# A two-layer graph kernel in five stages: the receiver blocks sorted by their number of edges, the middle stage moved into the first gather, the first stage cut to normalising beside setup

## The chip, the cores and the metric

One core of a Trainium2 chip runs the whole kernel. The metric is the time of one execution on the device in microseconds. A change of about 0.3% (15 us) can be told from none.

## What is computed

`x` holds 12,500 nodes of 256 float32 values. 200,000 edges `src -> dst` are sorted by `dst`; receivers are drawn as 12500 u^2, so low-numbered nodes have many edges and high-numbered ones few. Cut to what matters:

```python
h = relu(layernorm(x))
mean = segment_sum(h[src], dst) / max(count, 1)
x = x + concat(h, mean) @ W_left + b_left + h @ W_right          # layer 0
h = relu(layernorm(x))
r = h @ W.T + b
h = r / max(norm(r), 1e-12) * sigmoid(h @ mag_w.T + mag_b) * 1.5
scores = (h @ a_s)[src] + (h @ a_t)[dst]
w = softmax of scores over the edges of one receiver
z = expmap0(h + segment_sum(h[src] * w, dst))                    # tanh(|u|) u / |u|, cut at 0.95
x = x + z                                                        # layer 1
```

## The kernel before, in words

Nodes are cut into 98 blocks of 128 receivers. The sum over edges is a product: a *visit* takes 128 consecutive edges and one block, POOL gathers the 128 sender rows by an indirect DMA, PE multiplies them with a 128 x 128 one-hot matrix of receivers (two instructions for each float32 product, one for a transpose), and VectorE (DVE) adds the result to the block's 257 columns in the SBUF tensor `acc`, whose last column counts edges. Because a tile of 128 edges may straddle blocks, there are up to 1563 + 97 = 1660 visits, padded here to 1664, in 104 groups of 16 (`GV`). Four groups have a slot in `ring` (`SLOTS`).

The program is a row of `nc.Block()`s; within one, each engine has its own instruction stream, and between two all engines meet.

1. *Setup* (lines 200 to 484): edge lists are padded in DRAM, the rows of each visit are found, and index, location, offset and softmax tables of all visits are written to DRAM.
2. *First stage* (`project`, line 518, and the block at 553): in groups of 7 blocks, `x` is loaded (L565, L569, L572), normalised (L488, L623), transposed (L532), projected with the half of `W_left` that belongs to the mean (L541), and written to `table0` (L580); the transposed hidden rows go to `hidden0` (L577). Projecting ahead of the gather makes each gathered row already a projected one. POOL clears `acc` beside it (L557).
3. *Gather 0* (block at 703): `gathers` on POOL (L680), one-hots on DVE (L776), products on PE (L744), adds on DVE (L770). Beside it, for one block in each of the first 98 groups, `hT` and `x` are loaded (L718, L720), PE makes the product with the node's own weights (L750), DVE adds it to `x` and the bias (L782, L787), and ScalarE (ACT) stores it to `base0` (L729).
4. *Between the gathers* (blocks at 803 and 859): counts and the place of each receiver's last edge; then the *middle stage* for all 98 blocks, which adds the mean, normalises, projects with `w1` and writes `mid` and `table1`.
5. *Gather 1* (block at 1067): the same loop with softmax weights. ACT makes one-hots in two steps (L1170, L1177), DVE scales and adds (L1285). The softmax steps of group g + 1 run between the visits of group g, so a group is consumed only when the next one has landed.
6. *Final stage* (block at 1345): in 14 groups of 7 blocks, `table1` and `mid` are loaded, the largest score of each receiver is gathered (L1377, POOL), and `out` is written.

The order of work around the gathers is set by POOL's loop:

```python
for k in range(SLOTS):
    pool.wait_ge(s_go, 1)
    pool.wait_ge(s_free[k], q)
    pool.wait_ge(s_idx[k], q)
    for i in range(GV):
        pool.indirect_dma_start(rows[:, k, i * ROW:(i + 1) * ROW], None, table, ...)
```

A slot is free when DVE has added the group's last visit. Visits follow the edge list, so blocks are filled in order 0 to 97, and block 0 alone has some 158 tiles.

Of the kernel before, what the change touches and what calls it, by code (L numbers as in the profile page):

```python
# [3 lines left out]
def build_program(nc, x, src, dst, w_left, b_left, w_right, w_att, b_att, mag_w, mag_b, attn_w, out):  # L20
# [6 lines left out]
    AX = mybir.AxisListType.X  # L27

    P = 128
# [5 lines left out]
    GV = 16  # L35
    SLOTS = 4
    VISITS = -(-(TILES + BLOCKS - 1) // (GV * SLOTS)) * GV * SLOTS
    GROUPS = VISITS // GV
    ROUNDS = GROUPS // SLOTS
    VC = VISITS // P  # L40
    EDGE_ROWS = 1 + VISITS
    NO_NODE = 20000
    ROW = D + 4
# [3 lines left out]
    assert VISITS % P == 0 and BLOCKS % 2 == 0 and D == 2 * P  # L47
    assert NO_NODE - P * (BLOCKS - 1) >= P

    def dram(name, shape, dt=fp32):  # L50
        return nc.dram_tensor(name, shape, dt).ap()

    dst_rows = dram("dst_rows", (EDGE_ROWS, P), i32)
    src_rows = dram("src_rows", (EDGE_ROWS, P), i32)
    visit_src = dram("visit_src", (P, VISITS), i32)
    visit_loc = dram("visit_loc", (P, VISITS))
    visit_off = dram("visit_off", (1, VISITS), i32)
    visit_node = dram("visit_node", (2, P, VISITS))
    visit_pen = dram("visit_pen", (VISITS, 2 * P + 1))
    visit_link = dram("visit_link", (2, VISITS))  # L60
    visit_max = dram("visit_max", (VISITS + GV, P))
    table0 = dram("table0", (BLOCKS * P, ROW))
    table1 = dram("table1", (BLOCKS * P, ROW))

    hidden0 = dram("hidden0", (P, BLOCKS, D))
    base0 = dram("base0", (P, BLOCKS, D))
    mid = dram("mid", (P, BLOCKS, D))

    ctx = ExitStack()
    with ctx:  # L70
# [7 lines left out]
        ring = sb("ring", [P, SLOTS * GV * ROW])  # L78
        rows = ring[:, :].rearrange("p (s c) -> p s c", s=SLOTS)
        assert SLOTS * GV * ROW >= 10 * VISITS  # L80

        def tmp(i, dt=None):
            t = ring[:, i * VISITS:(i + 1) * VISITS]
            return t.bitcast(dt) if dt is not None else t

# [4 lines left out]
        pidx = sb("pidx", [P, 1])  # L90
        pidx_i = sb("pidx_i", [P, 1], i32)
        w0 = sb("w0", [P, 2, 2 * D])
        wr = sb("wr", [P, 2, D])

        w1 = sb("w1", [P, 2, D + 3])
        wraw = sb("wraw", [P, 2, D])
        b0_bc = sb("b0_bc", [P, D])
        b1_bc = sb("b1_bc", [P, D])
        attn_bc = sb("attn_bc", [P, 2 * D])
        attn_col = sb("attn_col", [P, 2, 2])  # L100
        biases = sb("biases", [P, 2])
        recv = sb("recv", [P, BLOCKS])
        last_edge = sb("last_edge", [P, BLOCKS], i32)
        nul = sb("nul", [1, 2])
        nmagb = sb("nmagb", [P, 1])
        eps = sb("eps", [P, 1])


        NG = 7
        NGROUPS = BLOCKS // NG  # L110
        assert BLOCKS % (2 * NG) == 0
        cursor = [0]

        def in_ring(width):
            at = cursor[0]
            cursor[0] += NG * width
            assert cursor[0] <= SLOTS * GV * ROW
            return ring[:, at:at + NG * width].rearrange("p (j c) -> p j c", j=NG)

        xg = [in_ring(D) for _ in range(2)]  # L120
        hg = [in_ring(D) for _ in range(2)]
        tg = [in_ring(D) for _ in range(2)]
        yg = [in_ring(ROW) for _ in range(2)]
        zg = tg
        bg = in_ring(D)
        stat = [sb(f"stat{k}", [P, NG, 2]) for k in range(2)]
        rstd = [sb(f"rstd{k}", [P, NG]) for k in range(2)]
        shift = [sb(f"shift{k}", [P, NG]) for k in range(2)]
        bn6 = [sb(f"bn6{k}", [P, 6]) for k in range(2)]
        xt = [sb(f"xt{k}", [P, D]) for k in range(2)]  # L130
        hT = [sb(f"hT{k}", [P, 2, P]) for k in range(2)]
        zt = [sb(f"zt{k}", [P, D]) for k in range(2)]
        junk = sb("junk", [P, D])

# [10 lines left out]
        class Chain:  # L145
# [10 lines left out]
            def mark(self, ins):  # L156

                ins.then_inc(self.sem, 1)
                self.count += 1
# [1323 lines left out]
```

## Time and profile before

| | |
|---|---|
| median of 3 runs | 4871.03 us (4864.39 to 4878.14) |
| the profiled execution | 4877.94 us, its span 4875.9 us |
| busy: PE, DVE, ACT, POOL | 61%, 52%, 33%, 69% of the span |
| granted TensorE clock, mean | 0.753 |
| DMA | 619 MB, 127 GB/s over the span |

Busy shares are averages over stages with different limits; what a stage is worth is read from its own stretch. POOL's share counts the instruction that starts an indirect DMA, not the transfer. The granted clock is a share of 2.4 GHz; it takes two levels, 0.50 (1.2 GHz) and 1.00.

### The profile page before, as it was taken

The page shows a single profiled execution, that of the slowest core. Times are in us where ns is not written, and L with a number is a line of the kernel's source. Part 1 is how long each engine was busy: PE and PEld are TensorE (multiplying, and loading weights), DVE is VectorE, ACT ScalarE, POOL GpSimd, SP SyncE. Part 2 cuts the span into 40 slices and gives each one's busy share as a digit, 9 for nine tenths or more (in the row PEclk, how much of TensorE's full clock was granted, in tenths as well). Part 3 has the DMA queues.
Part 4 walks back from the last instruction along what each step waited for, and adds up shares of the span by engine and source line. Part 5 has one row for each costly group of instructions (what it writes and reads, how often), then busy time and mean ns, then how long its engine had stood idle before and what let it go on. Part 6 is the DMA issues. An engine that isn't in the chain of part 4 may idle for free. (4 is left out here: it accounts for less than half of the span.)

```text
span 4875.9 us, 67177 instructions
## 1 busy us (share of the span) xinstructions
PE 2974.4 (61%) x9454; PEld 1946.6 (40%) x9454; DVE 2536.8 (52%) x8343; ACT 1621.6 (33%) x4809; POOL 3351.1 (69%) x3479
## 2 busy tenths in 40 slices
PE   1755555555555555555574777777777777767750
PEld 1633343343333333333353444444444444444430
DVE  4645555555555555555573444444444444444458
ACT  0510000000000000000174666666666666666655
POOL 2157777777777777777325777777777777777755
PEclk6877777777777777777786777777777777777775
DMA  2754444444444444444463444444444444444438
GB/s 76 257 153 127 127 127 127 126 127 127 127 127 129 128 127 127 126 127 116 114 217 109 111 110 110 110 111 110 110 110 110 110 110 110 110 110 111 110 104 263
DMA packets 391864, 619.25 MB, mean 127 GB/s; under 512 B 159291, under 2 KB 278473, under 8 KB 391404
## 3 DMA queue, kind: packets, MB, share of 16 engines
q0 software_dynamic: 163712, 445.00, 34.6%
q1 hardware_dynamic: 207740, 155.33, 10.9%
q10 hardware_dynamic: 19984, 15.30, 1.0%
q14 instruction: 415, 3.40, 0.2%
q8 instruction: 13, 0.21, 0.0%
HBM read 531.79 MB, written 85.14 MB: 127 GB/s over the span
## 5 line engine op out<-in xcount | busy, mean ns | idle before, releaser
L680 POOL DMA_INDIRECT ring<-table,idx_st x3328 | 3159.6, 949 | 1157.2 <-issue 1014.0
L744 PE MATMUL bank<-ring,onehot 128*128 128x257 f32 x3328 | 1128.3, 483 | 916.7 <-DMA ring<-table,idx_st 823.0
L1129 PE MATMUL bank<-ring,onehot 128*128 128x257 f32 x3328 | 1326.7, 536 | 266.4 <-ACT onehot L1177 265.2
L744 PEld LDWEIGHTS bank<-ring,onehot 128*128 128x128 f32 x3328 | 728.2, 238 | 1300.7 <-issue 733.3
L770 DVE TENSOR_TENSOR acc<-acc,bank 128x257 f32 x1664 | 702.1, 422 | 867.6 <-PE bank L744 810.2
L1285 DVE SCALAR_TENSOR_TENSOR acc<-acc,fcol,bank 128x257 f32 x1664 | 801.8, 482 | 587.5 <-PE bank L1129 469.7
L1129 PEld LDWEIGHTS bank<-ring,onehot 128*128 128x128 f32 x3328 | 763.2, 257 | 592.5 <-ACT onehot L1177 333.6
L1177 ACT ACTIVATE onehot<-hT,wcol,nwcol 128x128 f32<-128x128 f32 x1664 | 804.7, 484 | 472.5 <-DVE acc L1285 425.4
L731 ACT ACTIVATE nul<-eps 1x1 f32<-1x1 f32 x98 | 19.8, 202 | 1974.5 <-DMA base<-zt 1974.5
L1170 ACT ACTIVATE hT<-iota,loc_st 128x128 f32<-128x128 f32 x1664 | 635.5, 388 | 81.1 <-issue 77.3
L776 DVE TENSOR_SCALAR onehot<-iota,loc_st 128x128 f32<-128x128 f32 x1664 | 497.3, 311 | 138.5 <-issue 130.5
L1214 DVE TENSOR_TENSOR_SCAN fwd<-pen_st,bank 16x128 f32<-16x128 f32 x104 | 42.4, 408 | 484.9 <-PE bank L1098 473.7
L1098 PE MATMUL bank<-ident,ring 128*16 128x128 f32 x104 | 38.4, 370 | 357.7 <-DMA ring<-table,idx_st 357.7
L1098 PEld LDWEIGHTS bank<-ident,ring 128*16 128x16 f32 x104 | 9.7, 93 | 415.2 <-issue 361.9
L954 POOL TENSOR_TENSOR ring<-ring,scale 128x1792 f32<-128x1792 f32 x14 | 44.5, 3178 | 177.1 <-DVE ring L928 177.1
L1377 POOL DMA_INDIRECT top<-visit_max,staged x98 | 98.2, 1002 | 61.5 <-DVE staged L1408 32.0
L541 PE MATMUL bank<-w,ring 128*128 128x256 f32 x392 | 103.8, 400 | 19.1 <-ACT ring L638 19.0
L750 PE MATMUL bank<-w,hT 128*128 128x256 f32 x392 | 100.6, 379 | 0.0
L541 PE MATMUL bank<-w,hT 128*128 128x259 f32 x224 | 71.6, 458 | 38.3 <-ACT hT L999 38.2
L532 PE MATMUL bank<-ident,ring 128*128 128x128 f32 x392 | 71.6, 290 | 25.4 <-ACT ring L989 14.9
L541 PEld LDWEIGHTS bank<-w,ring 128*128 128x128 f32 x392 | 70.4, 194 | 34.5 <-ACT ring L638 22.6
L488 DVE BATCH_NORM_STATS2 bn<-ring 128x6 f32<-128x256 f32 x196 | 80.6, 411 | 6.7 <-DMA ring<-in_x 5.7
(190 smaller groups left out, 1920.3 us busy)
## 6 DMA issues: line engine op xcount, KB each, us to landing
ring<-table,idx_st POOLq DMA_INDIRECT x3328, 2.8
table<-ring SPq DMA_DIRECT2D x28, 910.0 KB, 4.9
hidden<-ring SPq DMA_DIRECT2D x14, 896.0 KB, 4.3
hT<-hidden SPq DMA_DIRECT2D x98, 128.0 KB, 2.8
base<-zt ACTq DMA_DIRECT2D x98, 128.0 KB, 3.2
ring<-base SPq DMA_DIRECT2D x14, 896.0 KB, 5.8
mid<-ring SPq DMA_DIRECT2D x14, 896.0 KB, 7.5
ring<-table SPq DMA_DIRECT2D x14, 896.0 KB, 9.9
```

Source lines behind the costliest of these rows:

```text
L488: chain.step(nc.vector.bn_stats(bn6[j % 2][:, :], x_in))
L541: last = nc.tensor.matmul(psum[4 + j % 4][:, 0:weights.shape[2]], copied(k, j, h), weights[:, h, :], start=(h == 0), stop=(h == 1))
L680: pool.indirect_dma_start(rows[:, k, i * ROW:(i + 1) * ROW], None, table, bass.IndirectOffsetOnAxis(idx_st[k][:, i:i + 1], 0))\
L744: nc.tensor.matmul(psum[VB[i % VIS]][:, 0:ACW], onehot[i % 4][:, :], rows[:, k, i * ROW:i * ROW + ACW], start=True, stop=True).then_inc(s_ ...
L750: last = nc.tensor.matmul(psum[BB[k % 2]][:, 0:D], hT[k % 2][:, h, :], w0[:, h, D:2 * D], start=(h == 0), stop=(h == 1))
L770: nc.vector.tensor_tensor(at, at, psum[VB[i % VIS]][:, 0:ACW], ALU.add).then_inc(s_acc0, 1)
L776: nc.vector.tensor_scalar(onehot[i % 4][:, :], iota[:, :], loc_st[k][:, i:i + 1], None, ALU.is_equal).then_inc(s_hot0, 1)
L1129: nc.tensor.matmul(psum[VB[i % VIS]][:, 0:ACW], onehot[i % 4][:, :], rows[:, k, i * ROW:i * ROW + ACW], start=True, stop=True).then_inc(s_ ...
L1170: nc.scalar.activation(square[i % 4], iota[:, :], ACT.Square, bias=loc_st[k][:, i:i + 1], scale=-1.0).then_inc(s_sq1, 1)
L1177: nc.scalar.activation(onehot[(i - 1) % 4][:, :], square[(i - 1) % 4], ACT.Relu, bias=wcol[u][:, i - 1:i], scale=nwcol[u][:, i - 1:i]).the ...
L1285: nc.vector.scalar_tensor_tensor(at, at, fcol[u][:, i:i + 1], psum[VB[i % VIS]][:, 0:ACW], ALU.mult, ALU.add).then_inc(s_acc1, 1)
L1377: pool.indirect_dma_start(top[k][:, j:j + 1], None, column, bass.IndirectOffsetOnAxis(staged[k][:, j:j + 1], 0))\
```

## The change

**What it does.** (1) Visits are numbered in another order: blocks 0 to 96 ascending by their number of edges, the last block last. Setup finds each block's edge count by a search over `dst`, ranks the blocks, and keeps the order in `block_of`. Group size is 17, and there are 98 groups, the last of 11 visits: 1660 visits. The k smallest blocks of 97 have at most k/97 of the edges, so block of rank k is complete when group k + 2 begins (`LAG`, checked by an assertion). (2) The middle stage of the block of rank k runs inside groups k + 2 and k + 3 of gather 0: count and mean, product with `w_agg` and `w_own`, `mid`, layer norm, product with `w1`, norms, `table1`. Three blocks remain behind the last group. (3) The first stage no longer projects. It loads `x`, normalises it and stores it to `table0`, and runs between the steps of setup. `hidden0` and `base0` are gone. (4) All stages up to gather 1 are one `nc.Block()`, so engines do not meet between them; semaphores order them (`stored_first`, `stored_middle`). (5) Rows of `table0` have 256 values instead of 260, those of `table1` 258; `mid` is stored by node (rows of 1 KB) instead of by partition (7 KB for 7 blocks).

The diff rewrites most of the file; cut to its core:

```diff
-    GV = 16
+    GV = 17
+    GROUPS = BLOCKS
+    LAST_VISITS = VISITS - (GROUPS - 1) * GV
+    LAG = 2
+    for k in range(BLOCKS - 1):
+        assert (k + 1) * E // ((BLOCKS - 1) * P) + k + 1 <= GV * (k + LAG)
...
+    CP, CK = 125, 5
+    CR = N // CP
+    CHUNKS = CR // CK
+    XB = 6
...
-    table0 = dram("table0", (BLOCKS * P, ROW))
-    mid = dram("mid", (P, BLOCKS, D))
+    table0 = dram("table0", (N, D))
+    mid = dram("mid", (BLOCKS * P, D))
...
+        x_chunks = x.rearrange("(p r) c -> p r c", p=CP)
+        h_chunks = table0.rearrange("(p r) c -> p r c", p=CP)
...
+            def load(c):                                            # SP
+                if c >= XB:
+                    sp.wait_ge(s_ps[c % XB], (c // XB) * 16)
+                sp.dma_start(xbuf[c % XB], x_chunks[:, c * CK:(c + 1) * CK, :]).then_inc(s_xl[c % XB], 16)
...
+            def store(c):                                           # ACT
+                act.wait_ge(s_h, CK * (c + 1))
+                act.dma_start(h_chunks[:, c * CK:(c + 1) * CK, :], xbuf[c % XB]).then_inc(s_ps[c % XB], 16)
+
+            for c in range(CHUNKS + 2):
+                if c < CHUNKS:
+                    deviations(c)
+                if c >= 2:
+                    store(c - 2)
+                if 1 <= c <= CHUNKS:
+                    normal(c - 1)
...
+            constants(); rows_ahead(); search_row()                 # DVE, steps of setup between chunks
+            chunk(0); block_ends(); chunk(1); ranks(); chunk(2); visit_steps()
+            chunk(3); visit_rows(); chunk(4); layer_weights(); offsets()
...
+            own.step(nc.vector.memset(acc[:, 0:ACC_USED], 0.0))
...
+            def group(r, k, g):                                     # PE, gather 0
+                n = visits_of(g)
+                a, b = rank(r, k, LAG), rank(r, k, LAG + 1)
+                pe.wait_ge(s_rows0[k], r * (GV * 16) + n * 16)
+                for i in range(n):
+                    pe.wait_ge(s_hot0, g * GV + (i + 1))
+                    pe.wait_ge(s_acc0, g * GV + (i + 1))
+                    nc.tensor.matmul(...)
+                    if i == 0 and there(b):
+                        transpose_b(*b)
+                    if i == 2 and there(a):
+                        transpose_a(*a)
+                    if i == 4 and there(b):
+                        multiply_b(*b)
+                    if i == 6 and there(a):
+                        multiply_a(*a)
...
+                    if i == 8 and there(b):                         # DVE, same group
+                        guard_b(*b)
+                    if i == 9 and there(a):
+                        middle(*a)
+                    if i == 10 and there(a):
+                        statistics(*a)
+                    if i == 11 and there(b):
+                        scale_b(*b)
+                    if i == 12 and there(a):
+                        shift_a(*a)
...
+                pool_setup(pool)
+                stored_first(pool)
+                gathers(pool, table0, D, s_free0, s_idx0, s_rows0)
+                stored_middle(pool)
+                gathers(pool, table1, RW, s_free1, s_idx1, s_rows1)
```

**Where instructions move.** SP in the first stage, before (`ring` holds the buffers of `x`; one group of 7 blocks):

```order
L565 DMA ring<-in_x 128x4x256 [waits s_h]
L569 DMA ring<-in_x 128x2x256 [waits s_h]
L572 DMA ring<-in_x 128x256
L577 DMA hidden<-ring 128x1792 [waits s_hTc]
L580 DMA table<-ring 128x7x260 [waits s_y]
```

and now (`x2` and `x4` are repeats; `s_ps` counts a buffer's stores):

```order
L306 DMA ring<-in_x 125x1280 x2
L299 DMA src_pad<-in_src 16x12500
L299 DMA dst_pad<-in_dst 16x12500
L317 DMA src_pad<-acc 1x128 [waits s_fill]
L318 DMA src_pad<-acc 8x128
L317 DMA dst_pad<-acc 1x128
L318 DMA dst_pad<-acc 8x128
L306 DMA ring<-in_x 125x1280 x4
L306 DMA ring<-in_x 125x1280 [waits s_ps0]
L306 DMA ring<-in_x 125x1280 [waits s_ps1]
```

Three loads and two stores per seven blocks became one load of 125 x 1280 values per chunk, the store being issued by ACT; from the seventh load on, each waits for the store of the chunk that had its buffer.

PE in gather 0, before, around the ninth visit of a group:

```order
L744 MATMUL bank<-ring,onehot 128x257 [waits s_acc0,s_hot0]
L747 REGISTER_ALU
L748 REGISTER_ALU [waits s_hid0]
L750 MATMUL bank<-w,hT 128x256 [waits s_b0]
L750 MATMUL bank<-w,hT 128x256
L742 REGISTER_ALU
L744 MATMUL bank<-ring,onehot 128x257 [waits s_acc0,s_hot0]
```

and now, from a group's first visit (`work` holds the block's rows; L912 and L914, two products each, follow the last row, then ten visits):

```order
L940 MATMUL bank<-ring,onehot 128x257 [waits s_acc0,s_hot0,s_rows00]
L920 MATMUL bank<-ident,work 128x128 [waits s_h1]
L920 MATMUL bank<-ident,work 128x128
L940 MATMUL bank<-ring,onehot 128x257 [waits s_acc0,s_hot0] x2
L900 MATMUL bank<-ident,work 128x128 [waits s_in0,s_m]
L900 MATMUL bank<-ident,work 128x128
L902 MATMUL bank<-ident,work 128x128 x2
L940 MATMUL bank<-ring,onehot 128x257 [waits s_acc0,s_hot0] x2
L928 MATMUL bank<-b_row,ones 128x259 [waits s_yb,s_cb]
L930 MATMUL bank<-w,work 128x259 x2
L940 MATMUL bank<-ring,onehot 128x257 [waits s_acc0,s_hot0] x2
L910 MATMUL bank<-b_row,ones 128x256 [waits s_mid,s_ca]
```

Two products of the block's own rows became six transposes and eight products, and each set waits for ACT.

POOL between the gathers, before:

```order
L954 TENSOR_TENSOR ring<-ring,scale 128x7x256 [waits s_sc2]
L953 REGISTER_ALU
L954 TENSOR_TENSOR ring<-ring,scale 128x7x256 [waits s_sc2]
L176 REGISTER_ALU
L176 COMPARE_AND_BRANCH
L859 UNCONDITIONAL_BRANCH
L1068 UNCONDITIONAL_BRANCH [waits barrier_Pool_Activation_PE_DVE_SP_gather]
L674 UNCONDITIONAL_BRANCH
L680 DMA ring<-table,idx_st 128x260 [waits s_idx10,s_free10,s_go1]
```

and now:

```order
L740 DMA ring<-table,idx_st 128x256 [waits s_idx00,s_free00]
L740 DMA ring<-table,idx_st 128x256 x16
L740 DMA ring<-table,idx_st 128x256 [waits s_idx01,s_free01]
L740 DMA ring<-table,idx_st 128x256 x10
L743 UNCONDITIONAL_BRANCH [waits s_tst1,s_mst1,s_mst0,s_tst0]
L740 DMA ring<-table,idx_st 128x258 [waits s_idx10,s_free10,s_blocks]
L740 DMA ring<-table,idx_st 128x258 x16
```

The scaling of the middle stage and the meetings of all engines are gone from between the last gather of `table0` and the first of `table1`; what is left is the wait for the stores of `table1` and `mid` (`s_tst`, `s_mst`).

## Rows read from the trace of the kernel before

**Rows 1.** windows by stage; us, busy us per engine (count), granted clock, DMA share, GB/s

```profile
0.00:127.70 127.70, 21.52 (x82) 15.34 (x82) 53.55 (x70) 0.00 (x0) 27.64 (x38) 0.65 0.25 79
127.70:283.70 156.00, 119.72 (x588) 96.16 (x588) 92.25 (x406) 87.08 (x225) 21.09 (x1) 0.93 0.73 249
283.70:2390.00 2106.30, 1196.93 (x3720) 802.64 (x3720) 1106.92 (x3524) 19.81 (x98) 1581.79 (x1664) 0.76 0.47 125
2390.00:2602.00 212.00, 136.20 (x592) 104.55 (x592) 149.43 (x699) 134.43 (x463) 44.48 (x14) 0.84 0.58 183
2602.00:4717.00 2115.00, 1499.99 (x4472) 927.96 (x4472) 1017.14 (x3224) 1294.93 (x3744) 1577.82 (x1664) 0.75 0.42 109
4717.00:4875.90 158.90, 0.00 (x0) 0.00 (x0) 117.45 (x421) 85.37 (x279) 98.24 (x98) 0.51 0.83 243
```

**Rows 2.** record of line 680 in each gather: duration, first and last start, idle before it

```profile
L680 POOL DMA_INDIRECT ring<-table,idx_st x1664: 942/949/1197, 283.8 to 2371.6; - x185
  issue: 507.0, 1663
...
L680 POOL DMA_INDIRECT ring<-table,idx_st x1664: 942/949/1108, 2602.2 to 4686.2; - x185
```

**Rows 3.** timeline of one group in gather 0: start, us, engine, line

```profile
1008.87 7.00 PE L744 MATMUL bank<-ring,onehot 128*128 128x257 f32 x18 [7.84 <-DMA ring<-table,idx_st]
...
1015.70 1.03 PE L750 MATMUL bank<-w,hT 128*128 128x256 f32 x4
...
1020.66 0.70 PE L744 MATMUL bank<-ring,onehot 128*128 128x257 f32 x2 [0.42 <-DVE onehot L776]
...
1021.98 0.42 DVE L770 TENSOR_TENSOR acc<-acc,bank 128x257 f32 x1 [0.41 <-DVE acc L770]
```

**Rows 4.** windows around and in that group, columns as in rows 1

```profile
1003.00:1008.80 5.80, 0.00 (x0) 0.00 (x0) 0.00 (x0) 0.20 (x1) 4.28 (x6) 0.57 0.51 142
...
1011.00:1013.00 2.00, 2.00 (x6) 1.54 (x6) 1.57 (x5) 0.00 (x0) 1.70 (x2) 0.50 0.45 119
...
1014.50:1016.00 1.50, 1.49 (x8) 1.01 (x7) 1.44 (x5) 0.00 (x0) 1.09 (x2) 1.00 0.36 89
```

**Rows 5.** first stage: timeline of PE at full clock, groups of VectorE by form

```profile
206.57 2.75 PE L541 MATMUL bank<-w,ring 128*128 128x256 f32 x12
...
209.17 0.82 PE L532 MATMUL bank<-ident,ring 128*128 128x128 f32 x6
...
L488 DVE BATCH_NORM_STATS2 bn<-ring 128x6 f32<-128x256 f32 x98 | 40.7, 416 | 6.7 <-DMA ring<-in_x 5.7 <-issue 0.9
...
L606 DVE SCALAR_TENSOR_TENSOR shift<-stat,rstd 128x7 f32<-128x7 f32 x14 | 2.3, 167 | 4.5 <-ACT rstd L496 4.5
```

**Rows 6.** windows with much DMA traffic, columns as in rows 1

```profile
122.00:123.00 1.00, 0.00 (x0) 0.00 (x0) 0.00 (x0) 0.00 (x0) 0.00 (x0) 0.50 1.02 419
...
170.00:200.00 30.00, 25.98 (x134) 21.01 (x133) 20.64 (x92) 18.40 (x49) 0.00 (x0) 1.00 0.85 297
...
4797.00:4865.00 68.00, 0.00 (x0) 0.00 (x0) 58.12 (x208) 44.97 (x143) 38.30 (x39) 0.50 0.94 274
```

**Rows 7.** DMA view of 124.0 to 125.5 us

```profile
DMA packets 16, 0.01 MB, mean 9 GB/s; under 512 B 14, under 2 KB 14, under 8 KB 16
```

**Rows 8.** timeline at gather 0's end, PE

```profile
2377.49 8.87 PE L744 MATMUL bank<-ring,onehot 128*128 128x257 f32 x24 [12.25 <-DMA ring<-table,idx_st]
```

**Rows 9.** DMA issues: KB each, median us to landing

```profile
base<-zt ACTq DMA_DIRECT2D x98, 128.0 KB, 3.2
...
ring<-table SPq DMA_DIRECT2D x14, 896.0 KB, 9.9
ring<-mid SPq DMA_DIRECT2D x14, 896.0 KB, 7.5
```

**Rows 10.** timeline at gather 1's end, PE

```profile
4691.32 0.39 PE L1098 MATMUL bank<-ident,ring 128*16 128x128 f32 x1 [6.44 <-DMA ring<-table,idx_st]
```

**Rows 11.** timeline, POOL's clear of acc

```profile
127.71 21.09 POOL L557 MEMSET acc<- 128x25186 f32 x1 [4.14 <-POOLq L453]
```

More of the change, by code:

```diff
@@ new lines, in build_program @@
+        s_sh = sem("s_sh")
+        s_h = sem("s_h")
+        s_blocks = sem("s_blocks")
+        s_to_pe = sem("s_to_pe")
+        s_from_pe = sem("s_from_pe")
+        TO_PE = {"rows ahead": 1, "block ends": 2, "ranks": 3, "visit steps": 4, "acc offsets": 5, "senders": 6,
+                 "receivers": 7, "visits ahead": 8, "runs": 9}
+        FROM_PE = {"rows ahead": 1, "block sizes": 2, "order": 3, "visits": 4, "weights": 6, "acc offsets": 7, "senders": 8,
+                   "receivers": 12, "visits ahead": 16, "runs": 17}
@@ new lines, in later, with banks, block_number, stored_first @@
+        def later(m):
+            return not isinstance(m, int) or m > 0
+        def banks(k):
+            return (0, 1, 2, 7) if is_last(k) else (3, 4, 5, 6)
+        def block_number(eng, k):
+            if is_last(k):
+                return LAST
+            return nc.s_assert_within(eng.value_load(block_of[0:1, bass.ds(k, 1)]), 0, LAST - 1,
+                                      skip_runtime_bounds_check_because="setup ranks blocks 0 to BLOCKS - 2 here")
+        def stored_first(eng):
+            for c in range(XB):
+                eng.wait_ge(s_ps[c], len(range(c, CHUNKS, XB)) * 16)
@@ new lines, in block_offset, with in_groups @@
+        def block_offset(dve, k, i):
+            return nc.s_assert_within(dve.value_load(off_st[k][0:1, i:i + 1]), 0, (BLOCKS - 1) * ACW,
+                                      skip_runtime_bounds_check_because="setup counts blocks 0 to BLOCKS - 1")
+        def in_groups(eng, group, first=0):
+            for r in range(first):
+                for k in range(SLOTS):
+                    group(r, k, r * SLOTS + k)
+            with eng.Fori(first, FULL) as r:
+                for k in range(SLOTS):
+                    group(r, k, r * SLOTS + k)
+            for g in range(FULL * SLOTS, GROUPS):
+                group(FULL, g - FULL * SLOTS, g)
@@ L1312, in build_program, with small @@
+        sat = [0]
+        def small(width):
+            t = work[:, sat[0]:sat[0] + width]
+            sat[0] += 8
+            return t
         s_hl = [sem(f"s_hl{k}") for k in range(2)]
```

2153 lines of the change are left out of this document (1116 added, 1037 removed).

## Prediction

> **What bounds the kernel now.** I read the windows by stage first [rows 1]: two gathers of 2106 and 2115 us hold 87% of the span; setup (127.7 us), first projection (156), middle (212) and final stage (158.9) share the rest. POOL leads in the gathers: 1664 indirect transfers each, and in the record of that line [rows 2] 1663 idle gaps with no releaser, 507 us in all, 0.30 us each. POOL never waits for a free slot or an index. From the first start to the last is 2087.8 us in gather 0 and 2084.0 in gather 1: 1.2555 and 1.2531 us a visit. The consumers idle: in one group [rows 3] PE starts at 1008.87 after waiting 7.84 us for rows, and the last accumulate ends at 1022.40, 13.5 us of a 20.1 us period. The granted clock in that group [rows 4] is 0.50 at 1011 and 1.00 from 1014.5; while PE idles between groups it falls (the stretch before this group averages 0.57). So time goes only where POOL is not gathering: ahead of gather 0 (283.8 us), between the gathers (last start 2371.6 to first 2602.2: 230.6) and behind (4686.2 to 4875.9: 189.7).
>
> **Gather 0.** 1660 visits: 1659 x 1.2555 = 2082.9 us, if consumers keep up with 17 visits in 21.3 us. A group now also carries one block's middle. PE gains 8 products of 256 columns, 16 instructions, less the 4 it loses, and 6 transposes. At full clock 12 such instructions take 2.75 us and 6 transposes 0.82 [rows 5]: 3.7 + 0.8 - 1.03 [rows 3] = +3.5 us. DVE gains an add at 0.42, a statistic (0.41 and about 0.25 behind it), and ten small operations at 0.17 [rows 5], against two adds at 0.42 removed: +2.0, with hand-offs +2.3. ACT gains some 3 us of work and four DMA issues; it had 20 us of this stage's 2106 [rows 1], and its loads run a group ahead. The base is 13.5 x 17/16 = 14.3. If PE's part hides behind DVE the group takes 16.6 us, if nothing does 20.1. Both fit in 21.3, and a shorter idle keeps the clock up. I take POOL's pace. The order of the blocks costs nothing: a visit costs the same for any block, and a block's middle, two groups behind, finds its adds done.
>
> **Gather 1**: 1659 x 1.2531 = 2078.9. Rows shrink from 1040 to 1032 bytes; POOL's time is per instruction.
>
> **Between the gathers.** The projection of 98 blocks is gone. The last rows land 5.9 us after the last start [rows 2, 8], but group 96 landed 10 us before that start and needs 16.6 to 20.1, so group 97 begins about 8 us behind it. Its 11 visits cost 12.5 x 11/16 = 8.6 (16 visits from 2377.5 [rows 8] to 2390) plus 5.8 for the middle in it: L + 22. Then the two last blocks go alone through some 18 dependent steps. At full clock PE has 16 products (2 x 3.7) and 12 transposes (1.6), 9 us; DVE and ACT have about 8, hand-offs 2 to 3: I take 20, from 14 to 30 (PE at half clock). Their stores land in about 3.2, as 128 KB does now [rows 9], so gather 1 starts about **46 us** after gather 0's last start (38 to 58) instead of 230.6.
>
> **Behind gather 1.** A group is consumed only when the next one has landed. From the landing at 4691.3 [rows 10] to 4717, 25.7 us hold 32 visits; now 28, of which five fewer at about 0.63 and one more at 0.87: -2.3. `mid` changes layout: pieces of 7 KB become 1 KB. The loop runs with the DMA engines 0.94 busy [rows 6]. Of two equal 896 KB loads, 7 KB pieces land in 7.5 us and 1 KB pieces in 9.9 [rows 9]. Between 0 and 14 x 2.4 = 33 us I take +6, near the low end, since landing times overlap. 189.7 - 2.3 + 6 = **193.4** (187 to 220). The Trainium skill, "DMA: Bandwidth & Descriptors", section Specifications, has pieces of 512 bytes already at line rate; by it the 6 would be 0. The two landing times, 7.5 and 9.9 us, speak against it.
>
> **Ahead of gather 0.** This is where the prediction is made. Work first: DVE's 100 statistics at about 0.53 us are 53 us, and its setup, now leaner, is below the 53.6 it has today [rows 1]; with ACT's 100 normalisations in the loop, engines alone would allow a first gather at about 118 us. But the stage moves 12,500 rows of 1 KB in and out again, 25.6 MB, and POOL waits for every store. The order of instructions shows each of these 40 transfers as 125 rows of 5 KB. A DMA is dealt out by its outer rows and not by bytes: in the 1.5 us in which the two single-row writes of `visit_link` drain (6.5 KB each) there are 16 packets, 14 of them under 512 bytes [rows 7]: each row went as one packet, so to one engine, though sixteen were free. Today's large transfers have 128, 84, 64 or 56 outer rows; 16 or 14 equal shares fit each. 125 has no equal shares up to 16 other than 5. If shares must be equal, **5 of 16 DMA engines** carry the whole stage, and loads and stores use the same five. The rate of one engine is 297 / (16 x 0.85) = 21.8 GB/s in the first stage and 419 / (16 x 1.02) = 25.7 with 6.5 KB pieces [rows 6]. With 5 KB pieces I take 24: 25.6 MB over 120 GB/s is 213 us (199 to 235). Other setup traffic: today's loads each engine for 0.25 x 127.7 = 32 us [rows 1]; tables that are gone or come later leave about 10. Start 3, last landing 4, gaps 6: first gather at **236 us** (213 to 258), with six buffers in flight to keep the five busy. The Trainium skill, "DMA: Bandwidth & Descriptors", section "Why a DMA increments its semaphore by 16 and not by 1", states this: the count is the largest number up to 16 that divides the outer size of both sides. By it the sum has 236 here, and without it 118. No row shows a transfer of 125 rows. Behind the start, DVE clears 16,449 columns of `acc`: by the 21.09 us for 25,186 [rows 11] 13.8 us, hidden, since the first group needs 17 x 1.26 + 3 = 24 us to land.
>
> **Sum.** 236 + 2082.9 + 46 + 2078.9 + 193.4 = 4637 us of span. The profiled execution has 2.0 us around its span (4877.94 against 4875.9) and lies 6.9 above the median of the runs, so against 4871.03 I predict **4632 us**, -4.9%.
>
> **Rivals.**
> 1. *All sixteen engines take part* (125 rows dealt 7 or 8 to each). The first gather starts at about 118 us: 4632 - 118 = **4514**. For it: nothing in the rows excludes uneven shares. Against: the outer sizes of every transfer seen fit equal shares, so nothing shows uneven ones either.
> 2. *PE becomes the bound of gather 0, and the kernel is slower.* If the granted clock stayed at 0.50 through the group, a product would take 4 x 0.229 = 0.92 us and a transpose 0.27: 17 x 0.92 + 8 x 0.92 + 6 x 0.27 = 24.6 us against 21.3. 98 x 3.3 = +323: **4955**. It decides from 23.8 us a group, where the loss eats the 239 gained. For it: half of every group runs at 0.50 today [rows 4], and DVE and PE now wait for ACT at seven points of the group, all in order. Against: more work leaves less idle, and at full clock it is at most 20.1.
> 3. *The middle fits only just*: with stalls a group takes 22.3 us, POOL waits for slots: 98 x 1.0 = +98, **4730**.
> 4. *The change doesn't do what it says*: blocks not complete when their middle is due, so that `count` waits. The rule in the code (edges of the k smallest blocks end by group k + 2) excludes it, and waiting would only move work to the tail; I fold it into 3.
>
> **How the numbers follow.** A measurement of this kernel tells about 0.3% (15 us) from no change. Forecast 0.86, sixteen engines 0.06, PE-bound and slower 0.04, just fitting 0.04. I lean on equal shares this much because the smallest case, one row, already goes whole to one engine. The forecast's own bounds are 213 to 258 (first start), 38 to 58 (between), 187 to 220 (end), and some us for POOL's pitch beside more DMA traffic: 4588 to 4684 holds nine tenths of it, so about 0.8 of all; 4514 and 4730 are the part left out. Faster 0.95, same 0.01, slower 0.04.
>
> **What would show it.** In the stage ahead of gather 0 the DMA share should be near 0.3 at 110 to 130 GB/s, with DVE waiting for the loads of x from the third chunk on, and a 640 KB load landing in 10 us or more; sixteen engines would show 250 GB/s or more. POOL's first gather should start at 213 to 258 and its gaps in both gathers stay at 0.30 us with no releaser. In gather 0, PE should start a group after an idle of 1 to 5 us and the granted clock should average above today's 0.76. About 46 us between the gathers, and 187 to 200 behind. Wrong would be: POOL waiting for DVE's slots, a first gather before 200 us, or a tail of more than 60.

## The result, and the profile after

The changed kernel takes 4690.0 us (median of 4 runs, 4686.85 to 4695.75) against 4871.8 before (median of 4; the 4871.03 above is of the first three), a ratio of 0.963 (95% interval 0.961 to 0.965). The forecast was 4632, its range 4588 to 4684: the direction held, the size did not, and the time lies above the range. The profiled execution has a span of 4693.9 us. By stage (windows of the kernel after, the columns of [rows 1]; the borders are POOL's first and last gathers):

```profile
0.00:220.20 220.20, 20.41 (x94) 18.09 (x94) 84.48 (x409) 62.64 (x142) 35.60 (x40) 0.72 0.40 153
220.20:2331.50 2111.30, 1564.61 (x5258) 1013.22 (x5258) 1218.26 (x4515) 368.61 (x1105) 1571.95 (x1659) 0.82 0.46 127
2331.50:2432.80 101.30, 72.06 (x222) 46.26 (x222) 44.96 (x190) 22.49 (x71) 0.98 (x2) 0.71 0.10 30
2432.80:4508.60 2075.80, 1443.77 (x4319) 902.80 (x4319) 994.48 (x3077) 1252.72 (x3640) 1570.39 (x1660) 0.77 0.42 109
4508.60:4693.90 185.30, 23.13 (x80) 11.62 (x79) 135.36 (x474) 109.58 (x351) 99.05 (x99) 0.59 0.72 210
```

The sum stage by stage, from the windows above and the terms of the prediction, in us:

| | before | forecast | after | after less forecast |
|---|---|---|---|---|
| ahead of gather 0 | 283.8 | 236 | 220.2 | -15.8 |
| gather 0, first to last start | 2087.8 | 2082.9 | 2111.3 | +28.4 |
| between the gathers | 230.6 | 46 | 101.3 | +55.3 |
| gather 1, first to last start | 2084.0 | 2078.9 | 2075.8 | -3.1 |
| behind | 189.7 | 193.4 | 185.3 | -8.1 |

So 56.7 us too little, though three quarters of the saving came, and the part where I thought the risk lay, the first stage, came out better. The whole of the loss, 83.7 us, is in gather 0 and directly behind it; the other stages came out 27 us better than forecast and hide a part of it.

**POOL does wait in gather 0.** The record of its line (duration, first and last start, idle before it):

```profile
L740 POOL DMA_INDIRECT ring<-table,idx_st x1660: 940/946/1018, 220.2 to 2331.5; - x185
  issue: 650.3, 1641
  DMA idx_st<-visit_src: 38.3, 19
```

Of the 650.3 us, 149.2 lie ahead of the first transfer; the other 501.1 are 0.31 us for each, as before. The 38.3 us are new: before, POOL waited for `idx_st` only at the gather's start. Without them it ran 9.9 us ahead of the 2082.9 forecast. SP loads a group's indices when VectorE (DVE) has freed the slot, so a wait for `idx_st` is a wait for DVE. POOL's waits over 1 us come only from 1413 us on. The waits on the other engines from 300 to 2300 us (us in total, times, longest):

```profile
PE bank L940 <- DVE onehot L1031: 479.4, 504, 5.8
DVE rcnt L971 <- issue: 78.1, 21, 4.3
POOL ring L740 <- DMA idx_st<-visit_src: 38.3, 19, 4.8
```

PE waited 8 us for rows in each group before [rows 3]; now it waits for DVE's one-hots. And DVE has 78.1 us in 21 stretches with no releaser. They stand where its loop over four groups turns back (timeline; L971 is its first instruction in a group):

```profile
1117.04 0.42 DVE L1021 TENSOR_TENSOR acc<-acc,bank 128x257 f32 x1 [0.43 <-PE bank L940]
...
1120.76 0.15 DVE L971 TENSOR_SCALAR rcnt<-acc 128x1 f32 x1 [3.30 <-issue]
...
1121.40 1.22 PE L940 MATMUL bank<-ring,onehot 128*128 128x257 f32 x2 [4.57 <-DVE onehot L1031]
```

DVE stands 3.3 us here (4.3 at most, 3.7 in the mean), and PE comes back after 4.6 us of idling with two instructions in 1.22 us, where 0.70 is the time at full clock. The windows of the four groups around this turn, from one L971 to the next:

```profile
1097.72:1120.76 23.04, 15.26 (x56) 10.01 (x56) 12.97 (x48) 4.00 (x12) 17.43 (x19) 0.92 0.47 128
1120.76:1144.06 23.30, 18.71 (x56) 12.16 (x56) 12.73 (x49) 4.00 (x12) 17.58 (x19) 0.72 0.45 130
1144.06:1165.63 21.57, 16.86 (x56) 10.99 (x56) 12.66 (x49) 4.00 (x12) 16.32 (x18) 0.83 0.48 127
1165.63:1185.83 20.20, 15.21 (x56) 9.75 (x56) 13.04 (x49) 4.00 (x12) 15.32 (x17) 0.92 0.46 133
```

At a granted clock of 0.92 a group takes 20.2 us. The group that ends with the turn takes 23.0, the next, with the clock at 0.72, takes 23.3, and the one behind it 21.6. The four take 88.1 us. Over 20 turns the means by place are much the same: 24.5 us with the turn in it, then 22.7, 20.9 and 20.5, together 88.7. From the 1st to the 96th of these instructions (276.5 to 2379.4) a group takes 22.1 us; POOL asks for 17 x 1.251 = 21.3. A turn alone would fit: 4 x 20.2 + 3.7 = 84.5 us against 85.1 for POOL. With what follows it, it doesn't. The consumers fall behind until all four slots are full, POOL waits, and at its last start (2331.5) PE still has 60.7 us of visits ahead of it.

**The first stage** did what the prediction said. Its steady part in windows, and DVE's start of two successive chunks:

```profile
100.00:120.00 20.00, 0.00 (x0) 0.00 (x0) 5.51 (x34) 6.88 (x17) 0.00 (x0) 0.50 0.32 132
120.00:140.00 20.00, 3.03 (x13) 2.63 (x13) 10.06 (x38) 6.83 (x16) 0.00 (x0) 0.50 0.32 133
```

```profile
114.71 0.43 DVE L461 BATCH_NORM_STATS2 bn<-ring 125x6 f32<-125x256 f32 x1 [6.83 <-DMA ring<-in_x]
...
124.37 0.43 DVE L461 BATCH_NORM_STATS2 bn<-ring 125x6 f32<-125x256 f32 x1 [6.83 <-DMA ring<-in_x]
```

A DMA share of 0.32 at 132 to 133 GB/s: 5 of 16 is 0.3125, and each of five engines moves 26.5 GB/s. A chunk (1.28 MB in and out) takes 9.66 us and DVE waits 6.8 of them for `x`.

### The profile page after: what moved, and what is told of

The parts are those of the page before. It is cut to its first block and busy times, and to the rows that moved or that the text cites. A ratio compares the mean times of both kernels' runs of the same rounds, so it can differ in the third digit from the quotient of the medians.

```text
span 4693.9 us, 69009 instructions
## 1 busy us (share of the span) xinstructions
PE 3124.0 (67%) x9972; PEld 1992.0 (42%) x9972; DVE 2477.5 (53%) x8664; ACT 1816.0 (39%) x5309; POOL 3278.0 (70%) x3457
## 5 line engine op out<-in xcount | busy, mean ns | idle before, releaser
L940 PEld LDWEIGHTS bank<-ring,onehot 128*128 128x128 f32 x3320 | 690.9, 231 | 1001.5 <-DVE onehot L1031 801.4
L1256 ACT ACTIVATE onehot<-work,wcol,nwcol 128x128 f32<-128x128 f32 x1660 | 801.7, 483 | 550.2 <-DVE acc L1364 528.1
L1200 PEld LDWEIGHTS bank<-ring,onehot 128*128 128x128 f32 x3320 | 756.8, 254 | 523.1 <-ACT onehot L1256 338.5
L1249 ACT ACTIVATE work<-iota,loc_st 128x128 f32<-128x128 f32 x1660 | 634.2, 388 | 14.7 <-ACT nwcol L1240 0.2
L807 ACT ACTIVATE work<-acc,rcnt 128x256 f32 x98 | 49.7, 508 | 612.3 <-DVE rcnt L974 610.2
L845 ACT ACTIVATE work<-bank,scale 128x256 f32<-128x256 f32 x98 | 46.4, 474 | 526.6 <-DVE work L1014 526.0
L1544 POOL DMA_INDIRECT work<-visit_max,work x98 | 98.2, 1002 | 58.4 <-DVE work L1575 28.8
L833 ACT ACTIVATE work<-bank 128x256 f32<-128x256 f32 x98 | 37.6, 383 | 224.8 <-PE bank L930 224.8
L811 ACT ACTIVATE work<-bank 128x512 f32<-128x512 f32 x98 | 58.5, 597 | 159.6 <-PE bank L902 159.6
L930 PE MATMUL bank<-w,work 128*128 128x259 f32 x392 | 113.9, 413 | 0.0
L912 PE MATMUL bank<-w_agg,work 128*128 128x256 f32 x392 | 112.7, 410 | 0.0
L914 PE MATMUL bank<-w_own,work 128*128 128x256 f32 x392 | 102.4, 384 | 0.0
L461 DVE BATCH_NORM_STATS2 bn<-ring 125x6 f32<-125x256 f32 x100 | 40.1, 401 | 101.5 <-DMA ring<-in_x 101.5
```

Of the source, the lines that this page charges most:

```text
L912: nc.tensor.matmul(to, tT[q][:, h * P:(h + 1) * P], w_agg[:, h, :], start=False, stop=False)
L914: last = nc.tensor.matmul(to, tT[q][:, D + h * P:D + (h + 1) * P], w_own[:, h, :], start=False, stop=(h == 1))
L930: last = nc.tensor.matmul(to, h1T[q][:, h * P:(h + 1) * P], w1[:, h, :], start=False, stop=(h == 1))
L940: nc.tensor.matmul(psum[VB[(k + i) % VIS]][:, 0:ACW], onehot[(k + i) % 4][:, :], rows[:, k, i * RW:i * RW + ACW], start=True, stop=True).t ...
L1200: nc.tensor.matmul(psum[VB[(k + i) % VIS]][:, 0:ACW], onehot[(k + i) % 4][:, :], rows[:, k, i * RW:i * RW + ACW], start=True, stop=True).t ...
L1249: nc.scalar.activation(square[(k + i) % 4], iota[:, :], ACT.Square, bias=loc_st[k][:, i:i + 1], scale=-1.0).then_inc(s_sq1, 1)
```

## Experiments

The theory on record from here: (a) gather 0 is now set by DVE, PE and ScalarE (ACT), whose group of 20.1 us leaves 1.2 us of POOL's 21.3, and the turn of the loop, with the low clock that follows, takes more than that; (b) the first stage is held by five DMA engines; (c) the stretch behind gather 0 is long because the consumers are behind, and because PE runs the last blocks at half clock.

**1. Fewer turns.** Eight groups in one turn.

```diff
-            with eng.Fori(first, FULL) as r:
-                for k in range(SLOTS):
-                    group(r, k, r * SLOTS + k)
+            with eng.Fori(first // 2, FULL // 2) as q:
+                for u in range(2):
+                    for k in range(SLOTS):
+                        group(q * 2 + u, k, (q * 2 + u) * SLOTS + k)
```

> One turn of the loop holds eight groups instead of four in gather 0 on VectorE, TensorE and ScalarE (11 turns instead of 22), nothing else changes. Theory (VectorE stands 3.3 to 4.1 us at each turn of its loop and TensorE comes back at half clock, so four groups take 88.8 us where POOL wants 85.4): eight groups now take about 171 us against 170.7 for POOL; gather 0 from first to last start falls from 2111 to 2083 to 2095 us, the stretch to the next gather from 101 to 55 to 80, the whole to about 4640. Rival A (the middle stage's products and hand-offs alone are too long for a group): gather 0 stays at 2105 to 2115 and the stretch at about 100, the whole at 4690. Rival B (POOL waits for the loads of its index table): no change either.

Gather 0 took 2077.3 us, less than the 2083 to 2095 expected, and the stretch behind it 80.1; the two runs took 4639.2 and 4660.1, their median 4649.6 (the span of the profiled one is 4637.4). POOL has no wait for indices left, but PE's last visit still ends 40.1 us behind POOL's last start: the consumers only just fail to keep up. The ten turns cost 3.3 to 4.0 us each, 3.7 in the mean, so the price does not grow with the length of the body: it is a price for each turn. Rivals A and B are out.

**2. Which engine's turn.** Only DVE without a loop.

```diff
-            in_groups(dve, group, first=2)
+            in_groups(dve, group, first=FULL)
```

> VectorE's gather 0 is written out without a loop, all other engines keep theirs. Theory (it is VectorE's turn that counts): no idle stretch of over 3 us with no releaser on VectorE, four groups take about 81 to 85 us, gather 0 2083 to 2088 us, the stretch behind it 50 to 65, the whole 4610 to 4635. Rival C (every engine's turn counts, TensorE's and ScalarE's as much as VectorE's): at most a third of that, 4665 or more. Rival A: no change, 4690. If straight code has to be fetched at a price of its own, idle time with no releaser appears elsewhere on VectorE.

4620.0; gather 0 2075.6, again below the range expected, and behind it 60.1. The waits from 300 to 2250 us:

```profile
DVE acc L1022 <- PE bank L941: 603.9, 625, 5.4
PE bank L941 <- DMA ring<-table,idx_st: 116.4, 43, 5.8
DVE acc L1022 <- issue: 61.5, 271, 1.6
PEld bank L941 <- issue: 46.8, 17, 4.5
```

DVE no longer stands ahead of a group; it waits for PE, PE waits for rows in 43 groups, and POOL, which has no wait for indices, sets the pace. PE's loop is still there and PE stands 46.8 us in 17 stretches with no releaser, up to 4.5 us, yet this costs nothing. So taking away DVE's turns is enough to undo the loss. What PE's and ACT's alone would have done beside DVE's was not run.

What happens in such a stretch, the trace of the kernel after shows too. DMA packets have a kind, and those of kind `instruction` are by their name loads of code. In DVE's stretch before 1120.76 (the DMA view of 1117.4 to 1120.8) there is one:

```profile
q14 instruction: 1, 0.01, 0.6%
```

It starts 2.6 us before DVE's next instruction. The same holds for all 21 stretches from 300 to 2300 us: in each an instruction packet starts 2.6 to 2.9 us before DVE goes on. With 141 such packets in 2000 us, one in each of 21 stretches of 3.7 us is no chance. So DVE's stand at a turn goes with a load of code; the packet itself takes 0.3 us, and what fills the 2.3 us behind it the trace does not show.

**3. A shorter group, all turns left.** Six of the ten instructions of the block's first product go (what that leaves out of the result is in the expectation).

> Leaves out 6 of the 10 instructions of the middle stage's first product (both halves with w_agg and one half with w_own), so x after layer 0 lacks these terms; every wait and hand-off stays. Theory (a group's length of 20.05 us plus the turn of the loop is just above POOL's 21.34): TensorE's 6 instructions are 1.5 us and VectorE waits for most of it, so a group takes 18.6 to 19.2 and four take 83 to 85 with the turn; gather 0 falls to 2083 to 2090, the stretch behind it to 50 to 70, the whole to 4615 to 4640, although the turns are all there. Rival (the turn alone, whatever the group's length): gather 0 stays at 2105 or more.

4616.3; gather 0 2077.9, behind it 54.5. As the theory had it: turns cost nothing once a group is short enough, and the rival (the turn alone) is out. The group itself came out otherwise than expected: 20.1 to 20.9 us in the mean between turns, not 18.6 to 19.2. The windows from 400 to 2200 us, first of this run, then of the kernel after:

```profile
400.00:2200.00 1800.00, 1337.23 (x4222) 847.17 (x4220) 1081.27 (x4059) 337.93 (x1014) 1362.25 (x1438) 0.77 0.47 131
```

```profile
400.00:2200.00 1800.00, 1353.29 (x4558) 877.26 (x4558) 1042.07 (x3909) 325.13 (x976) 1341.91 (x1417) 0.83 0.46 128
```

A group has 50 instructions on PE instead of 56, but one takes 0.317 us (1337.23 / 4222) instead of 0.297, at a granted clock of 0.77 in place of 0.83: half of the work taken from a group came back as longer instructions, at the slower clock. That cost nothing here, as the group only had to keep up with POOL.

**4. The same turn in the kernel before.** Its trace has such rows too (timeline, DVE, and DVE's waits from 300 to 2300 us):

```profile
1025.90 0.48 DVE L776 TENSOR_SCALAR onehot<-iota,loc_st 128x128 f32<-128x128 f32 x2 [3.49 <-issue]
1028.98 0.39 DVE L776 TENSOR_SCALAR onehot<-iota,loc_st 128x128 f32<-128x128 f32 x1 [2.60 <-issue]
```

```profile
DVE acc L770 <- PE bank L744: 765.7, 473, 22.5
DVE onehot L776 <- issue: 130.5, 46, 4.3
```

> The kernel before, with VectorE's gather 0 written out without a loop, nothing else. Theory (the same turn of the loop stands in the trace of before, but lies under VectorE's wait for rows): the idle time with no releaser on VectorE goes, and the time stays, 4871 within 0.3%. Rival (a turn of a loop costs wherever it stands): 24 turns of about 3.5 us, up to 84 us less, 4790.

Ratio 1.000 (0.999 to 1.001), 4871.1 us (10 runs against 13 of the kernel before). The waits in the same stretch:

```profile
DVE acc L771 <- PE bank L745: 948.9, 524, 22.9
DVE acc L771 <- issue: 3.0, 9, 0.5
```

The 130.5 us without a releaser are gone but for 3.0, and DVE waits 183 us longer for PE instead, which waits for rows. That is what cover means: such turns, worth nothing before, cost 70 us when the group had grown. A turn of this loop was even longer: the 46 stretches come in 23 pairs, 5.7 us a turn, with one instruction packet in each stretch, 1.8 to 2.0 us before DVE goes on. The first of the two rows above is the next thing that DVE does behind the last row of [rows 3]: the group from which the prediction took its 13.5 us ends where a turn begins.

**5. Warm around the turn.** Spare products on PE, 6 behind the last visit of a turn and 3 ahead of the next.

```diff
+                if k == 0 and there(b):
+                    spare(3)
                 for i in range(n):
...
+                if k == SLOTS - 1 and there(b):
+                    spare(6)
```

> The changed kernel with its loops of four groups and its whole transfers, plus spare products on TensorE around each turn of the loop: 6 behind the last visit of a turn, 3 ahead of the first visit of the next. It splits the price of a turn in two. Theory: VectorE's 3.7 us without work stay, but the half clock behind it (23.3 and 21.6 us for the next two groups where 20.1 is the length at full clock) goes; four groups then take about 84 us, less than POOL's 85.4, so gather 0 goes to 2077 to 2085 and the stretch behind it to 55 to 70, the whole to 4615 to 4635, although every turn is still there. Rival (the clock plays no part, the turn delays all engines by itself): 2105 or more and 4690; if the spare products are still running when VectorE is back they cost time, and it is over 4700.

4670.2; gather 0 2093.4, behind it 98.6. That is a third of the gain that was expected, and between the theory's range and the rival's. The group behind a turn went from a mean of 22.7 us to 20.4, at a clock of 0.87 instead of 0.76. But the two behind it went from 20.9 and 20.5 to 21.0 and 21.7, at 0.83 and 0.80 instead of 0.86, and the one with the turn stays at 24.5. Four groups take 87.5 us instead of 88.7, not the 84 expected: the low clock mostly moved to later groups. How a turn's price divides between standing and clock over the whole stage is not settled by this run.

**6. The five engines.** Each transfer of the first stage in two, at row 112.

```diff
+    PARTS = ((0, 112), (112, CP))
...
-                sp.dma_start(xbuf[c % XB], x_chunks[:, c * CK:(c + 1) * CK, :]).then_inc(s_xl[c % XB], 16)
+                for a, b in PARTS:
+                    sp.dma_start(xbuf[c % XB][a:b], x_chunks[a:b, c * CK:(c + 1) * CK, :]).then_inc(s_xl[c % XB], 16)
```

(the stores and the counts that are waited for likewise)

> Each load of x and each store of table0 in the first stage is issued as two transfers, of rows 0 to 111 and of rows 112 to 124 of its 125 outer rows; bytes, pieces and buffers are the same. Theory (125 outer rows go to 5 of the 16 DMA engines): 112 rows go to 16 engines and 13 to 13, so a chunk's load and store take well under 9.65 us, VectorE and ScalarE set the stage and the first gather starts at 110 to 140 instead of 220; gather 0 itself stays at about 2111 and 101 behind; the whole about 4600. Rival (the stage is bound by its two queues, its six buffers or the memory): the first gather stays at 200 or later, and twice as many transfers make it no earlier.

4591.1: the first gather starts at 123.2 instead of 220.2, and in windows of the first stage all engines work:

```profile
60.00:80.00 20.00, 3.69 (x16) 3.29 (x17) 16.16 (x75) 12.88 (x30) 8.04 (x9) 1.00 1.01 310
80.00:100.00 20.00, 3.85 (x17) 3.03 (x15) 17.31 (x101) 12.38 (x29) 0.00 (x0) 1.00 0.94 285
```

Gather 0 stays slow (2099.0 and 96.2 behind it). DVE, busy 17.3 of 20 us in the second window, is the busiest engine of the stage now.

**7. Ten engines.** `CP, CK = 100, 5` in place of `125, 5`: 100 outer rows.

> The changed kernel with x and table0 moved as 100 outer rows of 5 KB in 25 chunks in place of 125 rows in 20 chunks; bytes are the same, and transfers are whole. Theory (equal shares by the largest divisor up to 16: 10 engines): the DMA share of the first stage rises from 0.32 to at most 0.63, the traffic of x takes about 97 us instead of 194, and with 125 statistics on VectorE in place of 100 the first gather starts at 125 to 150; the whole 4595 to 4620. Rival (only row counts that are a multiple of 16 get more than a few engines, or the stage is bound by something else): 200 or later.

4636.5, above the 4595 to 4620 expected; the first gather at 147.9, as expected. Windows while little but `x` moves:

```profile
80.00:100.00 20.00, 4.51 (x18) 3.69 (x18) 17.36 (x89) 12.52 (x30) 0.00 (x0) 1.00 0.60 215
100.00:120.00 20.00, 0.00 (x0) 0.00 (x0) 11.36 (x70) 13.28 (x31) 0.00 (x0) 1.00 0.63 231
```

0.60 and 0.63, where 10 of 16 is 0.625. 100 is no multiple of 16, so the rival falls. Gather 0 took 2127.6 us here and 99.0 behind it, 14 us more together than in the kernel after with the same code for the stage (and with row 112 split, 17 less); and so the whole missed its range. A part of the difference is in DVE's turns: the 21 take 85.6 us here, 78.1 in the kernel after and 74.6 with row 112 split. In 20 of them here an instruction packet starts 3.8 to 4.1 us before DVE goes on, ahead of the one that starts 2.6 to 2.9 us before. Why the rest of a stage bound by its consumers varies so between kernels stays open.

**8. The last blocks.** The kernel of point 2 with 12 spare products where PE waits for ACT's means behind the last visit.

```diff
             even, odd = TAIL_A
+            for i in range(WARM):
+                nc.tensor.matmul(psum[3][:, 0:D], ident[:, :], w_own[:, 0, :], start=True, stop=True)
             transpose_a(*even)
```

> The run with only VectorE written out (60.1 us between the gathers), plus 12 products without use on TensorE (24 instructions) just behind the last visit of gather 0, where it waits for ScalarE's means, into a bank that nobody reads. Theory (the last three blocks' middle takes 36.5 us instead of the 24 forecast because TensorE runs it at a granted clock of 0.50 after standing still): at full clock two products sets of 5.2 us become 2.7 and the last pair 3.3 becomes 1.8, so the stretch between the gathers falls to 50 to 54. Rival (the hand-offs between the engines set the length): it stays at 58 to 62, or grows by what the products push back.

4616.7, and 56.6 between the gathers: above the theory's 50 to 54, below the rival's 58 to 62. The last visit ended 1.7 us later here; from that end to the next gather it is 34.9 us against 40.1. PE in the kernel of point 2 (timeline):

```profile
2321.99 0.69 PE L901 MATMUL bank<-ident,work 128*128 128x128 f32 x2 [6.50 <-ACT work L808]
...
2325.47 2.08 PE L913 MATMUL bank<-w_agg,work 128*128 128x256 f32 x4
2327.33 1.91 PE L915 MATMUL bank<-w_own,work 128*128 128x256 f32 x4
...
2345.53 2.09 PE L931 MATMUL bank<-w,work 128*128 128x259 f32 x4
```

and here:

```profile
2319.76 5.34 PE L957 MATMUL bank<-w_own,ident 128*128 128x256 f32 x24
2326.42 0.44 PE L902 MATMUL bank<-ident,work 128*128 128x128 f32 x2 [1.31 <-ACT work L809]
...
2328.39 1.13 PE L914 MATMUL bank<-w_agg,work 128*128 128x256 f32 x4
2329.36 1.03 PE L916 MATMUL bank<-w_own,work 128*128 128x256 f32 x4
...
2344.37 2.10 PE L932 MATMUL bank<-w,work 128*128 128x259 f32 x4
```

Two products (four instructions) in 1.03 to 1.13 us instead of 1.91 to 2.08; the last set, after another wait for ACT, is again at half clock (2.10). So the low clock of the first part is worth 5 us of the 40, though the whole moved by no more than its uncertainty.

**9. Both cures, three engines or one.**

> Both cures together: transfers of the first stage split at row 112, and gather 0 written out without a loop on VectorE, TensorE and ScalarE. If the two causes are independent, first gather at 123, gather 0 2076 to 2083, 55 to 60 us behind it, gather 1 2076 to 2082, 185 at the end: 4520 to 4528. If the turns of TensorE and ScalarE still cost something in the run with only VectorE written out, this one is 3 to 15 us below its neighbour; if straight code on three engines disturbs their code loading, it is above it.

> As before this one, but only VectorE written out. Theory: POOL already sets the pace with VectorE's turns gone, so the same 4520 to 4530; TensorE's and ScalarE's turns are covered. Rival (each engine's turn counts): 4535 to 4560.

4527.1 (4520.3 to 4530.7) and 4531.5 (4530.3 to 4531.6, just above its range). Point 2 took 70.0 us from the changed kernel and point 6 98.9, together 168.9; both cures took 158.5 to 162.9. So the two causes add up within 10 us. The 4 us between the runs are 0.1%: whether the turns of PE and ACT cost anything can't be told. PE's stretches with no releaser at its visits (41.3 us, up to 4.3, from 300 to 2150 us) shrink to 13.7, none over 2.2, when PE is written out too. Gather 0 takes 2078 us in both, so there they were covered.

**10. With warm last blocks.** Written out on three engines, split, 12 + 4 + 4 spare products.

> Split transfers, gather 0 written out on three engines (4527 us), plus spare products on TensorE behind gather 0: 12 ahead of the last blocks' transposes and 4 more at each of the next two places where it waits for ScalarE. Theory (the clock is at half in the last blocks' middle): the stretch between the gathers falls from 56 to 48 to 52, the whole to 4518 to 4524. Rival (hand-offs set it): 55 to 58 between the gathers, 4525 to 4530.

4519.6 (4516.2 to 4522.0), ratio to before 0.928 (0.927 to 0.929): 3.6% below the changed kernel (4519.6 / 4690.0). From the last visit to the next gather 31.3 us against 37.6 in the first run of point 9, but the last visit ended 23.4 us after POOL's last start instead of 18.7, so the stretch was 54.7 against 56.3, above the 52 expected and just below the rival's range. The 7.5 us against point 9 are under 0.2%, too few to be told from none.

## Why the prediction was wrong, step by step

- **Gather 0's pace: the step that failed.** "Both fit in 21.3 ... I take POOL's pace." The shortest groups, at a clock of about 0.92, take 20.1 to 20.2 us between turns, where 16.6 to 20.1 was forecast: the end at which nothing hides. In such a group DVE, in order, waits for PE behind each set of products (1.2 and 1.8 us) and for ACT. That would still have fitted; point 2 shows it. What the sum put at nothing is the turn of the loop, 3.7 us on DVE in every fourth group, with the low clock behind it. Four groups then take 88.7 us where POOL takes 85.1. How the 8 us above four short groups divide is open: 3.7 is the turn, and point 5 ties the rest only in part to the clock behind it. The row was in the trace of before (130.5 us of DVE's idle time without a releaser); the prediction took the time in which PE waits for rows as room for all engines. Of the signs named as wrong, two came: POOL waits for slots, and the tail is more than 60 (101.3 between the gathers). Without the turn the kernel takes 4620 us, inside the range and 12 from the forecast; that close it is by luck, since a first stage, a gather 0 and an end that came out 16, 7 and 8 us short of the forecast make up for 14 more between the gathers.
- **Rival 3** had the right mechanism with the wrong cause (stalls in the middle stage), 22.3 us a group where 22.1 came, and a chance of 0.04. Its price of 98 us came as 67: 28.4 from first to last start and 38.7 in the end of gather 0 (PE's last visit ended 60.7 us behind the last start, forecast 22).
- **Rival 2**, slower by a low clock, has its mechanism seen in part (0.72 in the group behind a turn), but it never held a whole stage; the mean in gather 0 rose from 0.76 to 0.82, as forecast.
- **The last blocks**, 24 us forecast from the last visit to the next gather, took 40.5. The path is the one forecast; its size was not. The largest term is PE's: it is busy 21.6 us there, forecast 9 at full clock, because nearly all of it runs at half clock and a third block's second product is in it. The waits for ACT are 6.5 us for the means and twice 2.0. Spare products took back 5 us of the 16 in point 8, and 6 between two other kernels in point 10.
- **The first stage** was right in mechanism: 220.2 against 236. The sized term was off by the rate of one engine: 26.5 GB/s instead of 24 makes 193 us of traffic instead of 213. The rule of the Trainium skill, "DMA: Bandwidth & Descriptors", section "Why a DMA increments its semaphore by 16 and not by 1", held three times: shares of 0.32 and 0.63 for 125 and 100 rows, and 123.2 us when split.
- **Gather 1 and the end.** 2075.8 and 185.3. Of the 185.3, the stretch behind the last group is about as long as before (189.7 less the 2.3 for fewer visits is 187.4). A load of `mid` lands in a median of 7.5 us in both kernels [rows 9]:

```profile
ring<-mid SPq DMA_DIRECT2D x14, 896.0 KB, 7.5
```

  My +6 was wrong because its premise was: the pieces did not change. The DMA views of the end, first before (from 4717 us), then after (from 4534 us), have the same packets, and nearly all are under 2 KB:

```profile
DMA packets 41415, 38.59 MB, mean 243 GB/s; under 512 B 3822, under 2 KB 41410, under 8 KB 41410
```

```profile
DMA packets 41415, 38.59 MB, mean 241 GB/s; under 512 B 3822, under 2 KB 41410, under 8 KB 41410
```

  `mid` lay in DRAM in runs of 7 KB before, but was moved in pieces of 1 KB then too. So the 9.9 and 7.5 us of two loads with equal pieces were no price of a piece's size, and say nothing against the Trainium skill, "DMA: Bandwidth & Descriptors", section Specifications, by which pieces of 512 bytes or more move at line rate. No run here tests that in this stage, as its pieces are the same in all.
- **The straight code.** Turns of the changed kernel's loop took DVE 3.3 to 4.5 us, no more for a body of eight groups than of four (point 1), and where its code is written out DVE has no stretch without a releaser over 1.6 us (point 2). The Trainium skill, "Runtime: NRT & Kernel Launch", section "Instruction fetch mechanics", says that instructions are loaded ahead in order only, and that a taken branch to code that is no longer held makes the engine wait for a load. The trace agrees: an instruction packet lies in each of DVE's stretches at a turn (point 2), and with three engines written out 146 such packets from 300 to 2300 us leave none on DVE over 0.6 us from 300 to 2150 us.

## What to carry to other kernels

Before work is moved under another engine's pace, list the idle time of the engine that will carry it by what ended it: only the part that ended with the arrival you mean to hide behind is room, and a stall with no releaser (here a loop's turn, once in four groups) stays and must be added to the group's length. Compare the mean over a whole turn of the loop with the pace, not one group. And count the outer rows of a transfer before its bytes: 125 rows used 5 of 16 DMA engines, 100 used 10, and splitting each transfer at row 112 took 97 us from a stage of 220.

## What the runs showed of the hardware

- A turn of the loop over groups costs VectorE 3.3 to 4.5 us in the changed kernel and its variants, whether the body is four or eight groups long, and 5.7 us in two stretches in the kernel before. Each of the 21 stretches of the changed kernel and the 46 of the kernel before, from 300 to 2300 us, has an instruction packet in it, which starts 2.6 to 2.9 and 1.8 to 2.0 us before VectorE goes on. In the run with 100 rows 20 of the 21 have one packet more ahead of it, and the mean is 4.1 us instead of 3.7.
- TensorE's granted clock gave back part of what was saved: with 50 instructions a group in place of 56 it was 0.77 instead of 0.83, and the busy time of a group fell by 5% (50 x 0.317 us against 56 x 0.297), not 11%.
- Spare products on TensorE where it would wait halved the time of the dependent products behind them (1.03 us for four instructions instead of 1.91), and cost nothing in point 8, where they ended 1.3 us before the wait did. Around a turn in the middle of steady work (point 5) they only sped up the group behind them; the low clock came two groups later.
- The share of the 16 DMA engines that is busy goes with a transfer's outer rows: 0.32 with 125 rows, 0.60 to 0.63 with 100, and 0.94 to 1.01 with 112 and 13.
- POOL's pitch for an indirect transfer differs by up to 0.3% with no change to it: in gather 1 it was 1.2512 us in the kernel after and 1.2551 in the run with split transfers; in the kernel before it was 1.2531, and 1.2514 in the run of point 4, whose gather 1 is the same.
